# An attention and feed-forward kernel: other order of the first transfers, own buffers for the last block, block 0's scores after half of q

**Trace summary.** The page is one execution under the profiler, slowest core; times in us unless marked ns, Lnnn a source line. Parts: engine busy times, 40 slices in busy tenths (PEclk is TensorE's granted clock), DMA queues, the critical chain, the costliest instruction groups (busy, mean ns, idle before and its releaser), DMA issues.

```text
span 867.5 us, 17149 instructions; the slowest of 8 cores (863.4 to 867.5 us)
## 1 busy us (share of the span) xinstructions
PE 807.0 (93%) x5130; PEld 426.5 (49%) x5130; DVE 506.4 (58%) x1128; ACT 609.1 (70%) x1286; POOL 202.0 (23%) x167
## 2 busy tenths in 40 slices
PE   0579996999999999999999999999999999999986
PEld 0344443464555546464554546464554546453554
DVE  2354455656666657656567656656666656434654
ACT  1267884778777777768777777777777777778610
POOL 1000023231404123231403123230503223232430
PEclk9979998999999999999999999999999999999998
DMA  9915621031121313021131303021131302011202
GB/s 159 235 33 129 111 75 35 1 107 54 73 87 49 110 41 120 1 98 61 51 110 50 110 19 140 2 99 61 50 110 50 111 1 100 10 50 50 94 5 97
DMA packets 12887, 63.96 MB, mean 74 GB/s; under 512 B 1920, under 2 KB 3456, under 8 KB 6272
## 3 DMA queue, kind: packets, MB, share of 16 engines
q1 hardware_dynamic: 10896, 55.69, 18.4%
q0 software_dynamic: 1904, 7.17, 5.1%
HBM read 49.33 MB, written 16.78 MB: 76 GB/s over the span
## 4 chain that ended last, share of the span: by engine, by line
PE 87%; DMA 5%; issue 3%; DVE 2%; ACT 1%; POOL 0%; DVEq 0%; ACTq 0%; SPq 0%; POOLq 0%
PE ps_x L523 15%; PE ps_o L563 14%; PE ps_m L540 13%; PE ps_m L664 12%; PE ps_o L565 12%; PE ps_m L616 6%; PE ps_m L634 6%; PE ps_m L598 3%; DMA s_x<-xn 2%; DMA s_wk<-wk 2%; PE ps_m L580 2%; PE ps_m L669 1%; ACT s_E L1413 1%; DMA s_x<-xt 1%; PE ps_x L723 1%
## 5 line engine op out<-in xcount | busy, mean ns | idle before, releaser
L1413 ACT ACTIVATE s_E<-ps_x 128x1024 bf16<-128x1024 f32 x512 | 520.8, 1022 | 176.0 <-PE ps_x L525 175.9
L563 PE MATMUL ps_o<-s_E,s_vs 128*128 128x512 bf16 x512 | 195.5, 382 | 2.4 <-DVE s_x L1130 1.5
L565 PE MATMUL ps_o<-s_E,s_vs 128*128 128x512 bf16 x512 | 194.1, 379 | 0.0
L664 PE MATMUL ps_m<-s_h,s_wwt 128*128 128x256 bf16 x960 | 123.1, 275 | 0.0
L540 PE MATMUL ps_m<-s_wv,s_h1T 128*128 128x512 bf16 x512 | 122.3, 380 | 0.1
L449 POOL TENSOR_TENSOR s_xsq<-s_x 128x1024 f32<-128x1024 f32 x15 | 28.4, 1892 | 385.9 <-DVE s_x L1130 385.9
L664 PEld LDWEIGHTS ps_m<-s_h,s_wwt 128*128 128x128 bf16 x960 | 91.1, 99 | 27.1 <-issue 13.4
L1413 ACT ACTIVATION_READ_ACCUMULATOR s_E<-ps_x 128x1 f32 x512 | 102.9, 201 | 0.0
L523 PE MATMUL ps_x<-s_qn,s_kn 64*128 64x512 bf16 x256 | 99.6, 389 | 2.7 <-ACT s_E L1413 1.9
L523 PE MATMUL ps_x<-s_qn,s_ks 64*128 64x512 bf16 x256 | 96.8, 378 | 3.8 <-ACT s_E L1413 3.3
L525 PE MATMUL ps_x<-s_qn,s_ks 64*128 64x512 bf16 x256 | 99.6, 389 | 0.0
(11 more groups left out here) (139 smaller groups left out, 1004.2 us busy)
## 6 DMA issues: line engine op xcount, KB each, us to landing
s_x<-xt SPq DMA_DIRECT2D x16, 1024.0 KB, 6.9
y<-s_x SPq DMA_DIRECT2D x15, 1024.0 KB, 3.9
s_xg<-xn SPq DMA_DIRECT2D x14, 1024.0 KB, 6.0
s_ks<-s_kn SPq DMA_DIRECT2D x30, 128.0 KB, 4.5
s_wv<-wv POOLq DMA_DIRECT2D x1, 2048.0 KB, 37.3
s_wwt<-wwt POOLq DMA_DIRECT2D x1, 2048.0 KB, 20.3
s_xg<-xn SPq DMA_DIRECT2D x2, 512.0 KB, 6.2
s_wk<-wk POOLq DMA_DIRECT2D x1, 1024.0 KB, 16.0
```

Of the source, the lines that this page charges most:

```text
L563: e.matmul(ps_o[:, 0:512], w, et[:, 0:512], start=(i % 16 == 0), stop=(i % 16 == 15))
L565: e.matmul(ps_o[:, 512:1024], w, et[:, 512:1024], start=(i % 16 == 0), stop=(i % 16 == 15)).then_inc(p_o, 1)
L664: e.matmul(out[:, o * 256:(o + 1) * 256], wwt[:, w0:w0 + 128], h2[:, d * 256:(d + 1) * 256], start=(d == 0), stop=False)
L1413: e.activation(etile(g), ps_x[g % 2][:], AF.Exp, bias=0.0, scale=SCALE, accum_out=spart[b % 2][:, i:i + 1]).then_inc(a_e, 1)
```

**Old kernel.**

- time, median of 3: 868.8 us (867.95 to 892.36)
- profiled execution: 869.11 us, span 867.5 us
- TensorE busy: 807.0 us (93%)
- ScalarE busy: 609.1 us (70%)
- VectorE busy: 506.4 us (58%)
- exp of one score tile: 1022 ns, then 201 ns to read its sum
- TensorE busy, 40 to 50 us: 2.77 of 10 us, granted clock 0.50
- TensorE busy, 840 to 850 us: 6.70 of 10 us, granted clock 0.83

**Reference program.**

```python
x = x + attention(layernorm(x), Mq, Mk, Mv)
x = x + ffn(layernorm(x), W, Wp, bp, sim, temp, Wd0.., Wu0..)

q = (x @ Mq).reshape(B, H, C, K)        # x is [16, 2048, 1024], H 8, K 64
k = (x @ Mk).reshape(B, H, C, K)
v = (x @ Mv).reshape(B, H, C, -1)
w = softmax(einsum('bhik,bhjk->bhij', q, k) * SCALE, axis=2)   # over i
out = einsum('bhij,bhjv->bhiv', w, v).reshape(B, C, -1)
# ffn: x @ W.T, plus one of four low-rank products (ranks 1, 2, 4, 8),
# chosen and weighted by a cosine gate on x @ Wp.T + bp
```

**Modification.** The queue of SyncE starts with quart, then block 0's tokens, and then block 1's without a wait for wk; block 2's tokens wait for the weight wv, and wv waits for block 1's tokens. K's exchange comes directly behind k, and block 0's first scores behind the first half of q; block 1's work is spread over the pairs from the fifth on, 8 pieces each. The last block's residual goes to `xg` (the buffer of tokens) and its second norm to `h1g` (that of the first norm), both unused by then. In the last steps the third feed-forward product of block 14 comes ahead of block 15's statistics.

```diff
+        def residual(b):
+            return xg if b == NBLK - 1 else x2[b % 2]
+        def normed(b):
+            return h1g.rearrange("p a b -> p (a b)") if b == NBLK - 1 else h2
...
             def load_residual(b):
-                if b >= 2:
+                if b == NBLK - 1:
+                    e.wait_ge(d_h1, 8 * b + 5)
+                    wait_parity(e, x_res, b - 2, 16)
+                elif b >= 2:
                     wait_parity(e, y_out, b - 2, 16)
...
-                e.dma_start(x2[b % 2][:], dr[f"xt{b // 8}"].ap()[:, c0:c0 + 2048]
+                e.dma_start(residual(b)[:], dr[f"xt{b // 8}"].ap()[:, c0:c0 + 2048]
                             ).then_inc(x_res[b % 2], 16)
...
+            e.dma_start(quart[:], dr["quart"].ap()).then_inc(W["quart"], 16)
             load_tokens(0)
-            e.dma_start(quart[:], dr["quart"].ap()).then_inc(W["quart"], 16)
-            e.wait_ge(W["wk"], 16)
             load_tokens(1)
             e.wait_ge(W["wq"], 16)
-            load_tokens(2)
             e.dma_start(simx, dr["simx"].ap()).then_inc(W["simx"], 16)
             e.dma_start(tmpt[:, 0:1], dr["tempw"].ap()).then_inc(W["tempw"], 16)
+            e.wait_ge(W["wv"], 16)
+            load_tokens(2)
...
             for t in range(1, NBLK + 2):
-                load_residual(t - 1)
+                if t < NBLK:
+                    load_residual(t - 1)
+                if t == NBLK - 1:
+                    load_residual(t)
...
             e.dma_start(wq[:], dr["wq"].ap()).then_inc(W["wq"], 16)
+            wait_parity(e, x_in, 1, 16)
             e.dma_start(wv[:], dr["wv"].ap()).then_inc(W["wv"], 16)
...
                 if pair == 0:
                     wait_swapped(e, b)
                     read_out(e, b - 1, "Q0")
+                if pair == (8 if b == 0 else 0):
                     read_out(e, b - 1, "Q1")
...
             keys(-1, 0)
             keys(-1, 1)
-            queries(-1, 0)
             swap_first(0)
             swap_first(1)
-            queries(-1, 1)
+            queries(-1, 0)
             for pair in range(16):
                 scores(0, pair)
                 if pair == 0:
+                    queries(-1, 1)
                     first_means(-1)
...
-                if pair >= 2:
-                    first_blocks(7 * pair - 14, 7 if pair < 15 else 5)
-                if pair == 9:
+                if pair >= 4:
+                    first_blocks(8 * pair - 32, 8)
+                if pair == 10:
                     first_means(0)
...
             ffn(t, 0)
             ffn(t, 1)
+            ffn(t, 2)
             statistics(t + 1)
-            ffn(t, 2)
             ffn(t, 3)
...
             def norm_last(half):
-                h3 = h2.rearrange("p (a b) -> p a b", b=256)[:, :, c]
+                h3 = normed(b).rearrange("p (a b) -> p a b", b=256)[:, :, c]
                 if half == 0:
-                    e.wait_ge(p_f, 4 * b)
+                    e.wait_ge(d_t, 2 * NBLK)
...
             add_ffn(t, 0)
             sum_last()
             add_ffn(t, 1)
+            add_ffn(t, 2)
             variance(t + 1)
             norm_last(0)
-            add_ffn(t, 2)
+            add_ffn(t, 3)
             norm_last(1)
-            add_ffn(t, 3)
```

More of the change, by code:

```diff
@@ L96 @@
 END = ((NBLK, "ST"), (NBLK, "P0"), (NBLK, "P1"), (NBLK, "G"), (NBLK, "F0"),
-       (NBLK, "F1"), (NBLK + 1, "ST"), (NBLK, "F2"), (NBLK, "F3"), (NBLK + 1, "P0"),
+       (NBLK, "F1"), (NBLK, "F2"), (NBLK + 1, "ST"), (NBLK, "F3"), (NBLK + 1, "P0"),
        (NBLK + 1, "P1"), (NBLK + 1, "G"))
@@ L397, in store_last @@
                     e.dma_start(dr[f"y{b // 8}"].ap()[:, c0:c0 + 512],
-                                x2[b % 2][:, u * 512:(u + 1) * 512]
+                                residual(b)[:, u * 512:(u + 1) * 512]
                                 ).then_inc(y_out[b % 2], 16)
+            e.dma_start(quart[:], dr["quart"].ap()).then_inc(W["quart"], 16)
             load_tokens(0)
-            e.dma_start(quart[:], dr["quart"].ap()).then_inc(W["quart"], 16)
-            e.wait_ge(W["wk"], 16)
             load_tokens(1)
             e.wait_ge(W["wq"], 16)
-            load_tokens(2)
             e.dma_start(simx, dr["simx"].ap()).then_inc(W["simx"], 16)
             e.dma_start(tmpt[:, 0:1], dr["tempw"].ap()).then_inc(W["tempw"], 16)
+            e.wait_ge(W["wv"], 16)
+            load_tokens(2)
             e.dma_start(wpn[:], dr["wpn"].ap()).then_inc(W["wpn"], 16)
@@ L481, in gpsimd_prog @@
             b = NBLK - 1
-            xx = x2[b % 2]
+            xx = residual(b)
             n = 10 * b
@@ L597, in project @@
                     c0 = d * 256 + tt * 128
-                    mm = e.matmul(out[:, 0:PN], h2[:, c0:c0 + 128], wpd[:, d, :],
+                    mm = e.matmul(out[:, 0:PN], normed(b)[:, c0:c0 + 128], wpd[:, d, :],
                                   start=(d == 0), stop=(d == DT - 1))
@@ L723, in last_main @@
                     e.matmul(last_bank(ot)[:, 0:256], wwt[:, w0:w0 + 128],
-                             h2[:, d * 256:(d + 1) * 256], start=(d == 0), stop=False)
+                             normed(NBLK - 1)[:, d * 256:(d + 1) * 256],
+                             start=(d == 0), stop=False)
             def last_up(ot):
@@ L1010, in norm_last @@
                 c = slice(half * 128, (half + 1) * 128)
-                h3 = h2.rearrange("p (a b) -> p a b", b=256)[:, :, c]
+                h3 = normed(b).rearrange("p (a b) -> p a b", b=256)[:, :, c]
                 if half == 0:
-                    e.wait_ge(p_f, 4 * b)
-                e.tensor_tensor(h3, x2[b % 2].rearrange("p (a b) -> p a b", b=256)[:, :, c],
+                    e.wait_ge(d_t, 2 * NBLK)
+                e.tensor_tensor(h3, residual(b).rearrange("p (a b) -> p a b", b=256)[:, :, c],
                                 m2[:, c].unsqueeze(1).broadcast_to([128, DT, 128]),
@@ L1238, in add_last @@
             def add_last(first, count, src):
-                xv = x2[(NBLK - 1) % 2][:, first * 256:(first + count) * 256]
+                xv = residual(NBLK - 1)[:, first * 256:(first + count) * 256]
                 e.wait_ge(p_y, first + count)
@@ L1443, in square_last @@
                 e.wait_ge(g_ln, 10 * b + 3)
-                e.activation(xsq[:], x2[b % 2][:, 1024:2048], AF.Square).then_inc(a_sx, 1)
+                e.activation(xsq[:], residual(b)[:, 1024:2048], AF.Square).then_inc(a_sx, 1)
             def norms(t):
@@ L1513, in scalar_prog @@
                              ).then_inc(a_h1, 1)
-            queries(-1, 0)
             e.wait_ge(p_ks, 2)
             e.copy(ks[0][:], ps_x[0][:]).then_inc(a_ks, 1)
+            queries(-1, 0)
+            exps(0, 0, 2)
             queries(-1, 1)
-            exps(0, 0, 2)
             first_norm(1)
```

**Outcome.** Run time stayed within half a per cent, down by 0.42%.

The kernel after takes 0.9958 of the time of the kernel before (95% interval 0.9938 to 0.9977): 3.7 us of 870 are gone, where 15.5 were forecast. Its profiled execution took 865.6 us, with a span of 863.9 us on the slowest core (core 5). Five of its eight executions were disturbed on two cores and lie at 886 to 890 us; the ratio leaves those out.

The account below looks back on a forecast made before the run. The prediction took TensorE (93% busy) as the bound, ScalarE's exps close behind, with nothing changed between the first and last blocks: 868.8 - 10.5 (start) - 5 (end) gives 853 us, range 846 to 861.

Parts of the forecast that it names:

- the start: First transfers through block 1's keys and scores: 10.5 us to be gained, against a possible stall on block 2's later tokens.
- Quart first brings block 0's keys to 19 to 21 us: Start: with the small matrix quart ahead of the tokens, block 0's keys begin at 19 to 21 us, not 24.85.
- Block 1's tokens come early, and its keys at 39 to 42 us: Start: tokens loaded 15 us earlier, there near 27; block 1's keys at 39 to 42 instead of 50.08, gaining 8 to 11.
- The lead of the start is kept: After block 1's keys: their gain of 8 to 11 us lasts, and 10.5 us counts in full toward the total time.
- The end gives 5 us: Last blocks: shorter TensorE waits for the last projections, the last statistics' input and the late residual, together some 5 us.
- The wait of the last projections: End: TensorE's 4.4 us wait loses about half, as projections no longer wait for all feed-forward matmuls; VectorE's norm stays.
- the last statistics: End: TensorE's 2.2 us wait for their input is filled by a third feed-forward step.
- the late residual: End: TensorE's 1.5 us wait for the attention add behind it goes, with the residual in its own buffer.
- Slower through a late wv, landing at 67 us: Start: wv starts near 30, keeps 37.3 us; block 0's values wait until 67, not 50; about 872 us; slower 0.03.
- some 2 us later: After the start: two more pairs of scores already done by block 1's keys spare TensorE some 2 us.

**Why the prediction was wrong.**

The main cause: most of the forecast gain, 10.5 of 15.5 us, was to come from the start, and the start gave nothing. There, quart in front of the tokens delayed the second half of block 0's tokens from 9.31 to 16.40 us, into the time in which wk fills the DMA engines, and a fixed order on ScalarE met the means of block 2 too late. Only the end gained. With the end's part alone the kernel took 0.9951 of the time before, as much as the whole change with 0.9958, and block 2's keys, a marker behind the start, began at a median of 87.4 us before and after. With quart issued by ScalarE's queue, so that the tokens were first on SyncE's again, and block 2's norm two exps later, the kernel took 0.9808, which is the forecast 853 us and a little less.

- *Quart first brings block 0's keys to 19 to 21 us.* This step failed. The forecast took the statistics as ready at 12 whatever was issued ahead of them. The tokens' second half moved from second to third on SyncE's queue and from 9.31 to 16.40 us of first use; the keys came at 26.07 instead of 24.85 (slowest cores; medians 26.0 and 23.4). With quart on ScalarE's queue and the later norm the half was used at 10.15 and the keys started at 20.17. With wk held until the tokens had landed, and quart in front, the half was used at 9.72 and the keys started at 20.81. That edit also held the identity and wq back, but wk is the one that the late transfer lands with: on each of the eight cores SyncE's third transfer landed, or was first used, within 0.4 us of wk's landing, in the kernel before (quart), in the kernel after (the second half) and with quart on ScalarE's queue (block 1's tokens), while wq landed at 24 to 27 us on the slowest cores. So it is wk, issued at 1.56 us, that holds up what SyncE issues third, behind that time. Block 1's tokens, the other suspect, are cleared: sent only after the half, they left its first use at a median of 16.4 us, as in the kernel after, and the time at 0.9969.
- *Block 1's tokens come early, and its keys at 39 to 42 us.* The tokens did come early, at 21.0 us instead of 38.3, and held nothing up. The keys came at 45.75, as the chain began with block 0's keys some 6 us later than forecast. In the kernel with quart on ScalarE's queue they came at 40.12, within the forecast. The gain is smaller than the forecast made it, as the 50.08 us that it counted from is the latest of the eight cores; from the median of before, 48.5, it was 2.3 us in the kernel after and 8.8 with quart on ScalarE's queue and the later norm.
- *The lead of the start is kept.* This second step failed without having been looked at. The forecast counted scores and pieces of TensorE, and not the place of block 2's means among them, though the diff moved these from the tenth pair to the eleventh. ScalarE stood 3.67 us for them with an exp ready, TensorE 2.34 us for that exp, and then the granted clock lay at 0.50 for the next 10 us (0.83 on the other cores). The lead of 2.3 us at block 1's keys was gone at block 2's. With that norm two exps later on ScalarE and no other edit, the wait went, the clock stayed at 1.00, block 2's keys began 4.2 us earlier (83.2 instead of 87.4), and the kernel took 0.990 instead of 0.9958, some 5 us. What of this was the wait and what the clock was not separated.
- *The end gives 5 us.* The mechanism was right and the size nearly. Alone it gave 0.49%, or 4.3 us. The wait of the last projections fell from 4.4 to 3.3 us and not by half, and 1.1 us were left of the 2.2 of the last statistics, which the forecast had filled; the wait of 1.5 for the late residual went.
- *Slower through a late wv, landing at 67 us.* Not seen: wv was issued at 21.6 us and landed 17.5 us later, at 39.1; before, it was issued at 3.3 and landed 37.3 us later, at 40.6. Why it took less was not tested. The forecast also took block 0's values as starting at 50 us before; their first matmul ran at 62.0 before and at 57.9 after.

So the 10.5 us were sound for a start without those two collisions: the kernel that has neither started block 1's keys 8.8 us and block 2's keys 10.8 us earlier than before, which leaves 2.0 for the forecast's "some 2 us later". What was missing was a look at the two orders that the change left as they were: wk's place in time, and the place of a small norm on ScalarE.

The Trainium skill says in DMA: Bandwidth & Descriptors, section Queues, rings and completion order, that SyncE and ScalarE each own a queue row on the same DMA engines and that an engine alternates between the rows. Both rows were at work in the traces, but no run here shows that the second row is what helped: quart on ScalarE's queue, issued at 1.06 us, landed in 6.1 us; as SyncE's first transfer, issued at the same time, in 2.3; and as SyncE's third, issued at 1.98 behind wk, in 15.8. How the rows of SyncE and GpSimd share the engines differs between the kernels: from 6 to 16 us SyncE's moved 0.30 MB and GpSimd's 1.27 before, and 1.01 and 1.05 after.

**What to carry to other kernels.**

A transfer put in front of others costs them more than its own bytes if it moves them behind the start of a large stream on another queue: look at the times of issue of all queues, and issue the small one early where nothing urgent stands behind it (here on ScalarE's queue). When work is moved on one engine, go through the other engines' fixed orders for what stands between two of their urgent instructions; a norm that could wait two exps longer stopped the exps and, with them, TensorE. A gain at the start is worth a marker further on (here block 2's keys): it shows at once whether the lead is kept.

**What the runs showed that was not expected.**

- The third transfer of SyncE, issued at about 2 us behind wk's issue at 1.56, took long whatever its size: 15.8 us for 64 KB of quart before, until 16.4 us for 512 KB of tokens after, 18.2 us for 1 MB with quart on ScalarE's queue. Each time it landed with wk, to within 0.4 us. With wk held back nothing on SyncE's queue was late: the 512 KB were used at 9.72 us, and the 1 MB of block 1's tokens behind them landed 9.7 us after their issue.
- A wait of 2.34 us on a TensorE that had otherwise stood 0.7 us in the 10 us around it was followed by 10 us at half clock on one core, although it was busy for all of them.
- The same end takes 45.5 us from block 14's statistics on six cores of the kernel with the end alone and 48.2 on the other two; the granted clock there, 840 to 850 us, is 1.00 on the six and 0.84 and 0.80 on the two. The two slow ones set the time. In the kernel after seven of the eight cores are like these two (48.2 to 48.5 us, clock 0.75 to 0.90), and one, at 1.00, takes 45.6. So some 3 us of the end go with the clock granted there.
